# Expert logits as extra value columns in a fused attention and mixture-of-experts block

## The diff under test

Wg, less its mean over the 256 rows, is folded with Wo and Wv into eight further columns of the value weights (`VL = D + E`). The weighed values then hold the attention's part of the logits. Eight more columns of the same matmuls (`WW = D + 2 * E`) give the input's part, from the normed input and its standard deviation. The sum of the two is the logit without the norm's scale: the choice of experts needs none, and the gate's exponential gets it as its scale. The four transposes, their copy, and the logit matmuls of each pair go. VectorE compares both chosen indices with the experts in one operation; it also takes the gap, and it chooses one step after the output instead of five; ranks follow after three steps instead of eight. One buffer of maxima is left instead of two each, the b1 load starts later, and the copies of W2 are in another order.

```diff
-X_STEP = [s + 3 for s in OUT_STEP]
-L_STEP = [s + 5 for s in OUT_STEP]
-R_STEP = [s + 8 for s in OUT_STEP]
+L_STEP = [s + 1 for s in OUT_STEP]
+R_STEP = [s + 3 for s in OUT_STEP]
...
             def values(p):
...
-                    ins = three(ps_v[:, a * D:(a + 1) * D],
+                    ins = three(ps_v[:, a],
...
             def weigh_values(u):
...
-                    pe.wait_ge(x1_done, 2 * b)
+                    pe.wait_ge(logit_ready, b)
...
-                        nc.tensor.matmul(ps_o[:, j, 0:D], hi, v_lo[:, kt], start=False, stop=False,
+                        nc.tensor.matmul(ps_o[:, j, 0:VL], hi, v_lo[:, kt], start=False, stop=False,
...
-            def transpose_x2(b):
-                pe.wait_ge(x2_ready, 2 * b + 2)
-                take(r_bank, (x2t_sb, b + 1))
...
-            def logits(b):
-                if b == 0:
-                    pe.wait_ge(wg_loaded, 16)
-                pe.wait_ge(x2t_sb, b + 1)
...
+            pe.wait_ge(consts_ready, 1)
+            pe.wait_ge(wg_loaded, 16)
+            for c in range(DC):
+                ins = nc.tensor.matmul(ps_mean[:, 0:E], mean_of, wg_sb[:, c], start=c == 0, stop=c == DC - 1)
+            ins.then_inc(wg_mean_ps, 1)
             pe.wait_ge(wqk_loaded, 32)
...
+            pe.wait_ge(wg_c_ready, 1)
+            for oc in range(DC):
+                for cc in range(DC):
+                    ins = nc.tensor.matmul(ps_wog[:, oc * E:(oc + 1) * E], raw[:, 3, cc, oc * P:(oc + 1) * P],
+                                           wg_c[:, cc], start=(cc == 0), stop=(cc == DC - 1))
+            ins.then_inc(wog_ps, 1)
...
+            pe.wait_ge(wog_ready, 1)
+            for dc in range(DC):
+                for oc in range(DC):
+                    ins = nc.tensor.matmul(ps_wbg[:, dc * E:(dc + 1) * E], raw[:, 2, oc, dc * P:(dc + 1) * P],
+                                           wog[:, oc], start=(oc == 0), stop=(oc == DC - 1))
...
             def v_high(p):
                 act.wait_ge(v_ps, p + 1)
-                copy(v_hi[:, 2 * p:2 * p + 2, 0:D], to3(ps_v, D)).then_inc(v_hi_done, 1)
+                for a in range(2):
+                    nc.scalar.activation(x_logit[:, 2 * p + a], ps_v[:, a, VL:WW], ACT.Copy, scale=x_std[:, p, a:a + 1])
+                copy(v_hi[:, 2 * p:2 * p + 2, 0:VL], ps_v[:, :, 0:VL]).then_inc(v_hi_done, 1)
...
             def save_max(b):
                 act.wait_ge(max_all_ps, b + 1)
-                if b >= 2:
-                    act.wait_ge(shifted, last(b - 2) + 1)
-                copy(max_all[:, b % 2], ps_m[:, 2 * P:4 * P]).then_inc(max_all_done, 1)
+                if b > 0:
+                    act.wait_ge(shifted, last(b - 1) + 1)
+                copy(max_all[:], ps_m[:, 2 * P:4 * P]).then_inc(max_all_done, 1)
...
-            def save_x2t(b):
...
             def gate_exp(b):
                 act.wait_ge(gap_ready, b + 1)
+                act.wait_ge(x1_scaled, b + 1)
...
-                nc.scalar.activation(ex[:], top_gap[:], ACT.Exp).then_inc(ex_ready, 1)
+                for k in range(2):
+                    ins = nc.scalar.activation(ex[:, k:k + 1], top_gap[:, k:k + 1], ACT.Exp, scale=x1_rstd[:, k:k + 1])
+                ins.then_inc(ex_ready, 1)
...
+                if s == OUT_STEP[-1]:
+                    for e in W2_ORDER[:3]:
+                        w2_high(e)
                 for b in at_step(X2_STEP, s):
                     x2_normalise(b)
+                    gate_exp(b)
...
-                if s == X2_STEP[-1]:
-                    for e in W2_ORDER[:2]:
-                        w2_high(e)
-                if s == L_STEP[-1]:
-                    for e in W2_ORDER[2:]:
-                        w2_high(e)
+            for e in W2_ORDER[3:]:
+                w2_high(e)
...
             def attention_out(b):
...
                     V.scalar_tensor_tensor(x1[:, k], ps_o[:, k, 0:D], inv_sum[:, k], x_res[:, k], ALU.mult, ALU.add
                                            ).then_inc(x1_done, 1)
+
+                for k in range(2):
+                    ins = V.scalar_tensor_tensor(logit[:, k], ps_o[:, k, D:VL], inv_sum[:, k], x_logit[:, 2 * b + k],
+                                                 ALU.mult, ALU.add)
+                ins.then_inc(logit_ready, 1)
...
             def choose(b):
-                dve.wait_ge(logits_ps, b + 1)
+                dve.wait_ge(logit_ready, b + 1)
                 if b > 0:
                     dve.wait_ge(hot_ready, b)
+                    dve.wait_ge(row_ready, b)
...
-                    ins = V.max_index(top_i[:, k], top[:, k], ps_top[:, k * E:(k + 1) * E])
-                ins.then_inc(top_ready, 1)
+                    ins = V.max_index(top_i[:, k], top[:, k], logit[:, k])
+                ins.then_inc(top_chain, 1)
+                V.tensor_tensor(top_gap[:], top[:, :, 1], top[:, :, 0], ALU.subtract).then_inc(gap_ready, 1)
+                dve.wait_ge(top_chain, 3 * b + 2)
+                apart(dve)
+                V.tensor_copy(top_f[:], top_i[:, :, 0:2]).then_inc(top_chain, 1)
+                dve.wait_ge(top_chain, 3 * b + 3)
+                apart(dve)
+                V.tensor_tensor(hot[:], iota_e[:, None, None, :].to_broadcast([P, 2, 2, E]),
+                                top_f[:, :, :, None].to_broadcast([P, 2, 2, E]), ALU.is_equal).then_inc(top_ready, 1)
...
+                for b in at_step(L_STEP, s):
+                    choose(b)
+                    if b == NP2 - 1:
+                        w2_low(0)
                 for b in at_step(R_STEP, s):
                     slots(b)
-                for b in at_step(L_STEP, s):
-                    choose(b)
...
-            def one_hots(b):
+            def masks(b):
...
-                G.tensor_copy(top_f[:], top_i[:, :, 0:2])
...
-                for k in range(2):
-                    for c in range(2):
-                        ins = G.tensor_scalar(hot[:, k, c], iota_e[:], top_f[:, k, c:c + 1], None, ALU.is_equal)
-                ins.then_inc(hot_chain, 1)
```

More of the change, by code:

```diff
@@ L31 @@
 OUT_ROWS = S + (1 + SPARE) * P
-VW = D + 2
+VW, VL, WW = D + E + 2, D + E, D + 2 * E
 LEAD, SUB_AHEAD, EXP_AHEAD, LOW_AHEAD = 5, 3, 2, 1
 BASE_SLOTS, LATE_SLOTS, LATE_FROM = 17, 4, 78
+RING = (BASE_SLOTS + LATE_SLOTS) * 4 * P
 EARLY_X = 8
@@ L115, in moe_block @@
         wg_sb = sb("wg_sb", [P, DC, E])
+        wg_c = sb("wg_c", [P, DC, E])
+        wog = sb("wog", [P, DC, E])
+        x_logit = sb("x_logit", [P, NT, E])
+        logit = sb("logit", [P, 2, E])
         pad_row = sb("pad_row", [P, ROW])
@@ L132, in moe_block @@
         x_rstd = sb("x_rstd", [P, NP2, 2])
+        x_std = sb("x_std", [P, NP2, 2])
         x_bias = sb("x_bias", [P, NP2, 2])
@@ L161, in moe_block @@
         v_hi = A("v_hi", [P, NT, VW], F32R)
-        v_lo = A("v_lo", [P, NT, D], F32R)
+        v_lo = A("v_lo", [P, NT, VL], F32R)
         q_hi, q_lo = (A(n, [P, 2, DC, 2 * P], F32R) for n in ("q_hi", "q_lo"))
@@ L166, in moe_block @@
         block_max = A("block_max", [P, 2 * P])
-        diag_max = A("diag_max", [P, 2 * P])
+        max_all = A("max_all", [P, 2 * P])
         with ExitStack() as under:
-            ring = sb("ring", [P, BASE_SLOTS + LATE_SLOTS, 4 * P], F32, under)
-        ring_lo = A("ring_lo", [P, BASE_SLOTS + LATE_SLOTS, 4 * P], F32R)
+            ring_all = sb("ring", [P, RING + 4 * (WW - D)], F32, under)
+        ring_lo_all = A("ring_lo", [P, RING + 4 * (WW - D)], F32R)
+        ring, ring_lo = (r[:, 0:RING].rearrange("p (k n) -> p k n", n=4 * P) for r in (ring_all, ring_lo_all))
         p_hi = A("p_hi", [P, 2, 4 * P], F32R)
-        max_all = A("max_all", [P, 2, 2 * P])
         x_late = ring[:, BASE_SLOTS:BASE_SLOTS + 2].rearrange("p k (a d) -> p k a d", d=D)
-        wb_hi, wb_lo = (ring_lo[:, BASE_SLOTS + 2 + n].rearrange("p (c n) -> p c n", n=D) for n in range(2))
+        wb_0 = (BASE_SLOTS + 2) * 4 * P
+        wb_hi, wb_lo = (ring_lo_all[:, wb_0 + n * DC * WW:wb_0 + (n + 1) * DC * WW].rearrange("p (c n) -> p c n", n=WW)
+                        for n in range(2))
+        mean_of = ring[:, 16, 0:P]
         raw = ring[:, 11:15].rearrange("p w (c n) -> p w c n", n=D)
         wot = ring[:, 15].rearrange("p (c n) -> p c n", n=D)
-        spare = ring[:].rearrange("p k n -> p (k n)")[:, 11 * 4 * P - SPARE * ROW:11 * 4 * P].rearrange("p (n d) -> p n d", d=ROW)
+        spare = ring_all[:, 11 * 4 * P - SPARE * ROW:11 * 4 * P].rearrange("p (n d) -> p n d", d=ROW)
         at.close()
@@ L200, in moe_block @@
         y_sb = B("y_sb", [P, FU, D])
+        past, past_tiles = (y_sb[:, 3 * n:3 * n + 3].rearrange("p u d -> p (u d)")[:, 0:FTP * E].rearrange(
+            "p (t e) -> p t e", e=E) for n in range(2))
         gate = B("gate", [P, FU])
@@ L205, in moe_block @@
         ps_s, ps_m, ps_o = ps[:, 0:2, :], ps[:, 2, :], ps[:, 3:5, 0:VW]
-        ps_x, ps_v, ps_r = ps[:, 5, :], ps[:, 6, :], ps[:, 7, :]
-        ps_top, ps_rank = ps_r[:, 0:2 * E], ps_r[:, 32:32 + 2 * E]
```

(77 more changed lines are left out.)

32 lines of the change are left out of this document (6 added, 26 removed).

## What the kernel has to compute

```python
x = L0_attn_in_features                      # (1, 4096, 256)
x = x + attn(layernorm(x), Wq, Wk, Wv, Wo)
x = x + ffn(layernorm(x), Wg, W1, b1, W2, b2)

def attn(x):                                 # one head
    Q, K, V = x @ Wq.T, x @ Wk.T, x @ Wv.T
    return softmax(causal(Q @ K.T / 16)) @ V @ Wo.T

def ffn(x):                                  # E = 8, H = 512, TOP_K = 2
    probs = softmax(x @ Wg)
    top_vals, top_idx = top_k(probs, 2)
    top_vals = top_vals / sum(top_vals)
    return sum over the two experts e of top_vals[e] * (relu(x @ W1[e] + b1[e]) @ W2[e] + b2[e])
```

## The kernel as it stood

| what | value |
|---|---|
| median of 3 runs | 823.64 us (821.97 to 824.48) |
| the profiled execution's own time | 823.14 us |
| its span | 821.3 us |
| TensorE busy, of the span | 745.4 us |
| VectorE busy | 557.3 us |
| ScalarE busy | 411.9 us |
| GpSimd busy | 328.7 us |
| 120 to 500 us: TensorE, VectorE, ScalarE busy | 365.0, 278.8, 228.3 us |
| 500 to 565 us: TensorE busy, granted clock | 37.9 us, 0.75 |

### One profiled run, no edit

The page is one execution under the profiler, slowest core; times in us unless marked ns, Lnnn a source line. Parts: engine busy times, 40 slices in busy tenths (PEclk is TensorE's granted clock), DMA queues, the critical chain, the costliest instruction groups (busy, mean ns, idle before and its releaser), DMA issues.

```text
span 821.3 us, 18539 instructions
## 1 busy us (share of the span) xinstructions
PE 745.4 (91%) x5695; PEld 709.2 (86%) x5696; DVE 557.3 (68%) x1320; ACT 411.9 (50%) x802; POOL 328.7 (40%) x525
## 2 busy tenths in 40 slices
PE   6988969999998999999999996817999999999995
PEld 5888969999998999999999996716999988899984
DVE  4676657777767676777676786656666666666663
ACT  4564446655645565656565775442333333333332
POOL 6115556536432333232222232430444444444444
PEclk9999989999999999999999998957999999999998
DMA  6011112111201001010100334542444444444443
GB/s 225 21 52 34 34 64 72 41 59 40 67 14 52 27 28 52 1 54 1 52 2 27 128 130 166 184 152 58 72 75 76 77 77 72 75 72 76 77 73 38
DMA packets 46113, 55.44 MB, mean 67 GB/s; under 512 B 4832, under 2 KB 41440, under 8 KB 45792
## 3 DMA queue, kind: packets, MB, share of 16 engines
q1 hardware_dynamic: 31360, 34.64, 14.1%
q0 software_dynamic: 13568, 18.90, 12.6%
q10 hardware_dynamic: 1120, 1.06, 0.4%
HBM read 30.43 MB, written 24.15 MB: 66 GB/s over the span
## 4 chain that ended last, share of the span: by engine, by line
PE 75%; DVE 9%; POOL 5%; issue 4%; ACT 3%; DMA 2%; POOLq 0%; DVEq 0%; SPq 0%; ACTq 0%
PE ps L416 46%; PE ps L503 7%; PE ps L507 7%; PE ps L505 6%; PE ps L627 4%; POOL xg_rows L1258 2%; PE ps L603 2%; DVE ring_lo L845 2%; DVE x L932 1%; PE ps L528 1%; DVE stat L936 1%; DVE ring L915 1%; DVE pair_max L888 1%; ACT p_hi L706 1%; PE ps L517 1%
## 5 line engine op out<-in xcount | busy, mean ns | idle before, releaser
L503 PE MATMUL ps<-v_hi,p_hi 128*128 128x258 f32 x528 | 156.2, 296 | 20.5 <-DVE ring_lo L845 20.2
L1282 POOL DMA_INDIRECT out<-y_sb,xf x71 | 110.5, 1557 | 153.7 <-ACT y_sb L816 120.2
L416 PE MATMUL ps<-q_hi,xt_hi 128*128 128x256 f32 (+1 forms) x544 | 157.5, 290 | 0.0
L416 PE MATMUL ps<-q_lo,xt_hi 128*128 128x256 f32 (+1 forms) x544 | 154.1, 283 | 0.0
L416 PE MATMUL ps<-q_hi,xt_lo 128*128 128x256 f32 (+1 forms) x544 | 154.0, 283 | 0.0
L507 PE MATMUL ps<-v_hi,ring_lo 128*128 128x258 f32 x528 | 150.8, 286 | 0.0
L505 PE MATMUL ps<-v_lo,p_hi 128*128 128x256 f32 x528 | 150.0, 284 | 0.0
L503 PEld LDWEIGHTS ps<-v_hi,p_hi 128*128 128x128 f32 x528 | 101.5, 192 | 24.7 <-issue 19.4
L845 DVE TENSOR_TENSOR ring_lo<-ring,p_hi 128x512 fp32r<-128x512 f32 (+1 forms) x136 | 91.4, 672 | 40.8 <-ACT p_hi L706 40.4
L690 ACT COPY ring<-ps 128x512 f32<-128x512 f32 (+1 forms) x136 | 77.9, 573 | 58.9 <-PE ps L416 58.8
L416 PEld LDWEIGHTS ps<-q_lo,xt_hi 128*128 128x128 f32 x544 | 104.4, 192 | 0.0
(11 more groups left out here) (178 smaller groups left out, 1664.8 us busy)
## 6 DMA issues: line engine op xcount, KB each, us to landing
xf<-xg_rows SPq DMA_DIRECT2D x71, 130.0 KB, 2.4
w_lo<-in_L_ffn_W SPq DMA_DIRECT2D x16, 512.0 KB, 4.0
x_res<-in_L_attn_in_features SPq DMA_DIRECT2D x16, 256.0 KB, 2.9
out<-x SPq DMA_DIRECT2D x16, 256.0 KB, 2.2
ring<-in_L_attn_in_features SPq DMA_DIRECT2D x8, 256.0 KB, 3.4
b_sb<-in_L_ffn_b SPq DMA_DIRECT2D x1, 2048.0 KB, 7.1
x_early<-in_L_attn_in_features SPq DMA_DIRECT2D x6, 256.0 KB, 5.9
out<-y_sb,xf POOLq DMA_INDIRECT x71, 3.8
```

The lines of the kernel that those rows point to most:

```text
L416: ins = nc.tensor.matmul(dst, a, b, start=start and k == 0, stop=stop and k == n - 1, skip_group_check=not check)
L503: nc.tensor.matmul(ps_o[:, j], hi, v_hi[:, kt], start=i == 0 and n == 0, stop=False, skip_group_check=True)
L1282: G.indirect_dma_start(out=out, out_offset=bass.IndirectOffsetOnAxis(ap=xf[:, u, C_TOK:C_TOK + 1].bitcast(U32), axis=0), in_=y_sb[:, u], i ...
```

## Expected

TensorE was taken to set the pace through most of attention. Terms -18.5 + 7 + 13 - 7 - 3 + 2 gave -6.5 us, taken as -9 as the 13 may partly be absorbed: likeliest 815 us, range 803 to 826.

## On the chip

The edit saved 1.4% of the run time.

The changed kernel took 811.17 us (median of 4 runs, 809.65 to 813.24) against 822.81 us in the same session for the kernel before: a ratio of 0.986, with a 95% interval of 0.982 to 0.989, or 11.6 us less. The profiled execution took 813.24 us itself, the longest of the four, with a span of 811.5 us; that of before took 823.14 us, so the two traces lie 9.9 us apart. Here are its page's first lines and, of part 5, the lines of the product.

A forecast was written before the change was run, and what follows sets the result against it.

The forecast's parts named there:

- The time and the direction: Whole kernel: likeliest 815 us, with chances of 0.74 for faster, 0.10 for the same and 0.16 for slower.
- Transposes and logit matmuls gone from TensorE: Attention, first 15 pairs: removing 0.44 us of transposes and 0.79 us of logit matmuls a pair saves 18.5 us.
- TensorE sets the pace: Through most of attention TensorE is busy 365 of the 380 us from 120 to 500 us; what leaves its queue is saved.
- Columns: 7 us: Eight more columns in 1,584 weighing matmuls cost 5.8 us, sixteen more in 192 value matmuls 1.4 us.
- VectorE late at each pair's end: Two logit operations add about 0.35 us, the earlier choice some 0.65 us: 1 us for 13 pairs, 13 us back.
- The second part, 0.65 us: At each pair's end the choice, about 1.4 us, precedes the low part with 0.93 us slack; some 0.65 us more shows.
- Near 509 us ScalarE stood behind the gap: Near 509 us ScalarE stood behind the old gate difference, which delayed a product; its removal counts 3 us saved.
- The start: 2 us: At start-up, the extra matmuls cost about 2 us.
- The tail: 7 us: After the last sum's reciprocal, without transposed copy, logit matmuls and GpSimd one-hots, and weight copies moved ahead, scattering starts 7 us earlier.
- The other side, 829 us by exponentials that slip: Choice delays shift and low part, ScalarE's exponentials slip, each pair loses 2.2 us: 829 us; chance of slower 0.16.

## Review

### Why the prediction was right, and where its terms were not

Two parts of the change carry the measured 11.6 us, and they are of like size: the new order of the small work at each pair's end, and the transposes and logit matmuls that TensorE no longer does. With the old order restored alone the kernel took 821.4 us instead of 811.2, with TensorE's work put back alone 821.9. The net gain sits where the order acts, in pairs 1 to 4, where pairs are short. Before the change the gap between the two chosen experts' logits was taken on GpSimd behind four scatters of about 1 us each, and ScalarE stood for it 20.7 us in four waits between 44 and 130 us. Those four pairs took 85.4 us before and 73.7 us after; with the old order restored alone they took 87.2 us, with TensorE's work put back alone 74.8. TensorE's saving is earned late, from pair 8 on, and is spent in the long stretch and at the start: pairs 5 to 14 took 366.2 us before and 367.2 us after, and the start 6.1 us more.

Point by point:

- *The time and the direction.* Forecast were 815 us and faster; it is 811.2. That the sum came out near is luck in good part: the gain of TensorE's work (18.5 us) and the cost at each pair's end (13 us) were both too large and cancelled, and the gain of the order in the early pairs was not in it at all.
- *Transposes and logit matmuls gone from TensorE: 18.5 us.* Put back alone, they cost 10.7 us. In pairs 8 to 14 the price of 1.23 us a pair holds (1.28 measured). In pairs 1 to 7 together only 0.6 us came back: TensorE had idle time there, and the 6.8 us at half clock in pair 7, worth up to 3.4 us, were gone when the work was put back. The step that failed is "TensorE sets the pace", taken from the window of 120 to 500 us and used for all 15 pairs; pairs 1 to 3 end before it begins.
- *Columns: 7 us.* The starts of weighing matmuls lie 119.7 ns apart before and 123.0 after, of value matmuls 120 and 125: 3.3 ns x 1,584 = 5.2 us and 5 ns x 192 = 1.0 us, 6.2 us in all. With the eight columns of the weighing matmuls left out alone the kernel took 806.6 us, 4.6 less. The Trainium skill, "TensorE: Matmul & The Clock Gate", section "Back-to-back issue gap", gives columns / 2.4 + 2.5 ns for a matmul by itself at 2.4 GHz. For these matmuls, which follow each other, the slope agrees (3.3 ns for eight columns) and the distance does not (an estimate of 113 ns by that page for 266 columns, 123.0 measured).
- *VectorE late at each pair's end, 1 us a pair, 13 us.* The mechanism is there, the size was wrong. The wait of the next product at the end of pair 13 grew from 0.59 to 0.86 us, as much as the two logit operations take in the chain. The second part, 0.65 us because the choice comes ahead of the low part, hardly shows: TensorE's waits for low parts in pairs 8 to 14 sum to 6.3 us against 5.7, and with the old order restored those pairs took 280.8 us against 279.6 with the new one. What the new order does cost lies in pair 7 and was not forecast: the scatters, now earlier, hold up the norm figures of the next input tiles on GpSimd, ScalarE stood 4.3 us for them and TensorE 3.3 us, and the pair took 35.9 us where it took 31.2 before and 30.8 with the old order. Up to 3.4 of these some 5 us came by the clock, which was at 1.2 GHz for 6.8 us there.
- *Near 509 us ScalarE stood behind the gap: 3 us.* This was the right mechanism in the wrong place. Pair 15 got 1.6 us shorter. The same wait had 20.7 us between 44 and 130 us, which the prediction does not count. The gap alone on VectorE, in the old kernel, gave 818.3 us instead of 823.9.
- *The start: 2 us.* It was 6.1. The three groups of small matmuls took 1.0, 1.7 and 0.95 us, 3.7 together, and the clock was at 2.4 GHz from 17.7 us on instead of 9.8. With Wg's mean moved behind the first product, that product started at 5.6 us instead of 8.2, the clock still rose at 17.5 us, and the kernel took 810.5 us. In four kernels whose start programs are the same (only the second has narrower weighing matmuls) the end of pair 0 goes with the clock's rise: 47.1 us where it rose at 11.3 (the old order restored), 47.8 at 12.5 (columns left out of the weighing matmuls), 49.3 at 16.1 (TensorE's work put back), 50.2 at 17.7 (the changed kernel). From 47.1 to 50.2 is 3.1 us, about half of the 6.1, and goes with work at 1.2 GHz; with the earliest rise the start costs 3.0 us, not far from the 2 forecast. Why the rise came at such different times is open.
- *The tail: 7 us.* The first scatter came 15.7 us after the last reciprocal before, and 8.8 us after: 6.9 us, as forecast. But the first sorted rows were fetched only 3.4 us sooner. Windows of before, then of after, between the last reciprocal and that fetch (last two columns: DMA share, GB/s):

```profile
530.60:540.00 9.40, 2.87 (x12) 2.50 (x12) 4.31 (x9) 3.45 (x5) 1.38 (x4) 0.76 0.67 244
540.00:545.00 5.00, 0.41 (x7) 0.24 (x6) 1.65 (x15) 3.35 (x5) 2.33 (x12) 0.50 0.00 0
545.00:554.00 9.00, 0.00 (x0) 0.00 (x0) 8.01 (x16) 2.52 (x3) 4.79 (x8) 0.50 0.54 179
```

```profile
524.46:534.00 9.54, 0.32 (x6) 0.24 (x6) 7.15 (x32) 4.85 (x9) 4.12 (x13) 0.77 0.93 350
534.00:545.00 11.00, 0.00 (x0) 0.00 (x0) 7.25 (x14) 1.70 (x2) 3.59 (x4) 0.50 0.76 242
```

  Before, the loads of W2 and of the last bias, b2, had landed by 539 us, and the first scatter was issued at 546.3. After, the first scatter was issued at 533.3 us, and the loads were still running. SyncE's issues, and the landing of b2 (1 MB) after the change and before it:

```profile
526.09 0.47 SPq L373 DMA_DIRECT2D b_sb<-in_L_ffn_b  x1
526.60 0.45 SPq L346 DMA_DIRECT2D w_lo<-in_L_ffn_W  x1
527.11 0.49 SPq L377 DMA_DIRECT2D b_sb<-in_L_ffn_b  x1
```

```profile
b_sb<-in_L_ffn_b SPq DMA_DIRECT2D x1, 1024.0 KB, 11.4
```

```profile
b_sb<-in_L_ffn_b SPq DMA_DIRECT2D x1, 1024.0 KB, 6.1
```

  The 2 MB of b1 landed after 7.2 us, at 533.3 us, just as the first scatter was issued. What the scatters met was what b1 had pushed back: the last of W2 until 534.7 us and b2 until 538.5. The scatters' own packets move only from 537 us on in the trace, beside those of the pads. Issuing the pads earlier changed nothing (812.7 us); the last scatter then took 6.65 us to land where it had been 2.51. That an earlier b1 load would free the scatters is argued from these times; putting it back where it was wasn't tried.
- *The other side, 829 us by exponentials that slip.* It did not happen; TensorE's waits for low parts sum to 18.7 us where they were 20.2.

As a ledger: TensorE 10.7, order 10.2 and tail 3.4 are gained, columns 5.6 (4.6 by the run, 1.0 by the distances) and the start 6.1 lost. That makes 12.6 us against 11.6 measured. It is no proof: the parts overlap, the loss in pair 7 lies within the order's 10.2, start and tail come from single traces, and single runs of one kernel lie 2 to 6 us apart.

### What to carry to other kernels

In engines that take their work in order, look for the tiny operation that waits for another engine's long one: its length says nothing, the wait in brackets behind it does. Read the waits for each stretch, the short first rounds of a triangular loop above all; the share of the steady state does not hold there. After a reordering, look where the long operation stands now: the scatters that left one queue made another, shorter one in pair 7. Work taken from the busiest engine pays only where that engine is what everything waits for, and a tail that starts sooner gains no more than its transfers allow.

### What the runs showed of the hardware

- Half clock came with idle time of TensorE, and costs beyond it. After the change the granted clock fell to 1.2 GHz at 68.9, 126.9 and 198.6 us, near TensorE waits of 2.68, 2.55 and 3.28 us that ended at 68.2, 127.5 and 199.3 us, and stayed down for 3.4, 3.4 and 6.8 us. With the transposes and logit matmuls put back, only one such stretch of 3.4 us was left before the last pair, at 53.6 us. So extra work on TensorE may partly have been paid for by the clock that it kept up: 10.2 us less at half clock are up to 5.1 us. Whether the work or a chance of timing kept the clock up was not separated.
- With one and the same start program the clock was at 2.4 GHz from 11.3, 12.5, 16.1 and 17.7 us on in four kernels, with TensorE's first matmul between 7.2 and 7.8 us. So the small matmuls at the start are not shown to hold the clock down, and a start can differ by 3 us without a change in it. With Wg's mean moved, TensorE was idle for only 0.42 us between 5.6 and 18 us, and the clock rose at 17.5 us. The kernel before was at 2.4 GHz 4.0 us after its first matmul.
- An indirect scatter of 128 rows held GpSimd mostly for 1.0 to 1.3 us, at the longest for 1.9, with 0.3 us of issue between two. The Trainium skill, "GPSIMD Engine Reference", section "4. When to use GPSIMD", says that Q7 cores generate the descriptors of a DMA issued through it. That fits what the trace shows, an engine busy for the length of each scatter's issue.
